# Attention heads on quarters of the array's rows, with the causal mask as a product of its own

**Profile.** One profiled execution on the slowest core, in us unless ns is written; L12 is line 12 of the kernel. 1 busy time (PEld: TensorE's weight loads), 2 busy tenths in 40 slices (PEclk: granted clock), 3 DMA queues, 4 the chain that ended last, 5 costly groups with the idle time before them and its releaser, 6 DMA issues. The chain is left out here.

```text
span 811.0 us, 14440 instructions
## 1 busy us (share of the span) xinstructions
PE 732.0 (90%) x4894; PEld 443.5 (55%) x4894; DVE 595.4 (73%) x1110; ACT 464.9 (57%) x800; POOL 264.7 (33%) x350
## 2 busy tenths in 40 slices
PE   7659699999999999999999889788899999999984
PEld 6326444344444444444444434267777888888773
DVE  7528679789999989989999676437277555886576
ACT  3222047777778787777777376615265666764231
POOL 6300013233332222323333112367006716611770
PEclk9869559999999999999999988979599999999997
DMA  6658203366544555442545000179146868863440
GB/s 215 178 107 220 69 1 75 79 186 171 134 135 151 157 170 176 117 125 77 132 110 146 3 25 19 62 226 316 59 131 213 262 196 234 255 204 127 116 131 27
DMA packets 78891, 112.30 MB, mean 138 GB/s; under 512 B 15780, under 2 KB 59620, under 8 KB 76708
## 3 DMA queue, kind: packets, MB, share of 16 engines
q1 hardware_dynamic: 68884, 81.67, 36.0%
q0 software_dynamic: 9280, 29.11, 10.8%
q10 hardware_dynamic: 656, 0.59, 0.4%
HBM read 59.92 MB, written 50.99 MB: 137 GB/s over the span
## 5 line engine op out<-in xcount | busy, mean ns | idle before, releaser
L823 ACT ACTIVATE probs<-psum 128x1024 f32<-128x1024 f32 (+3 forms) x384 | 290.2, 816 | 136.5 <-PE psum L1000 134.7
L1156 DVE TENSOR_REDUCE max_parts<-psum 128x8 f32<-128x1024 f32 (+2 forms) x192 | 235.2, 1225 | 67.8 <-PE psum L974 64.6
L1014 PE MATMUL psum<-probs,v_aug 128*32 128x512 f32 (+3 forms) x1536 | 170.3, 517 | 4.9 <-POOL probs L693 4.3
L693 POOL TENSOR_SCALAR_AFFINE_SELECT probs<-probs 128x512 f32<-128x512 f32 x128 | 82.6, 645 | 268.7 <-ACT probs L823 268.7
L1000 PE MATMUL psum<-qs,ks 64*128 64x512 f32 (+3 forms) x768 | 159.4, 414 | 3.7 <-ACT probs L823 3.4
L1000 PEld LDWEIGHTS psum<-qs,ks 64*128 64x128 f32 x768 | 74.7, 191 | 131.5 <-ACT probs L823 112.0
L1163 DVE TENSOR_REDUCE max_parts<-psum 128x1 f32<-128x512 f32 x192 | 130.5, 680 | 0.0
L974 PE MATMUL psum<-km,qs 64*128 64x128 f32 (+2 forms) x704 | 95.0, 342 | 37.3 <-DMA km<-k_parts 23.0
L1513 PE MATMUL psum<-w_all,v_aug 128*128 x376 | 101.0, 392 | 0.7 <-ACT v_aug L1378 0.6
L974 PEld LDWEIGHTS psum<-km,qs 64*128 64x128 f32 x704 | 59.3, 196 | 61.9 <-issue 23.6
L986 PE MATMUL psum<-km,qs 64*128 64x512 f32 x192 | 85.9, 447 | 0.2
(11 more groups left out here) (172 smaller groups left out, 826.2 us busy)
## 6 DMA issues: line engine op xcount, KB each, us to landing
v_aug<-x_sorted SPq DMA_DIRECT2D x94, 128.0 KB
y_sorted<-v_aug SPq DMA_DIRECT2D x94, 128.0 KB, 2.5
km<-k_parts SPq DMA_DIRECT2D x62, 160.0 KB
x_sorted<-g_rows POOLq DMA_DIRECT2D x6, 1536.0 KB, 9.5
y_sums<-g_sign SPq DMA_DIRECT2D x32, 256.0 KB, 4.9
qs<-q_parts SPq DMA_DIRECT2D x62, 128.0 KB
ks<-k_parts SPq DMA_DIRECT2D x64, 64.0 KB
w_all<-in_L_ffn_we_dram SPq DMA_DIRECT2D x16, 256.0 KB, 6.5
```

The costliest lines, as they stand in the source:

```text
L693: pool.affine_select(out=tile, in_=tile, compare_op=ALU.is_ge, fill=0.0, base=0, pattern=[[0, REP], [1, P]], channel_multiplier=-1).then_i ...
L823: act.activation(probs[s % (LAG + 1)][:, 2 * hh:2 * hh + 2, off:TT], psum[:, 2 * hh:2 * hh + 2, off:TT], ACT.Exp, scale=SCALE).then_inc(p_ ...
L1014: last = pe.matmul(bank[sum_bank][32 * h:32 * h + 32, off:TT], v_aug[:, group, c, :], probs[s % (LAG + 1)][:, h, off:TT], start=(c == 0), ...
L1156: dve.tensor_reduce(out=max_parts[:, :, h0:h1, slice(*tiles), slot], in_=psum[:, wide_bank:wide_bank + 2, :].rearrange("p a (s w) -> p (a ...
```

**Timings so far.**

- median of 3 runs: 809.96 us (808.83 to 812.81)
- profiled execution, its own time: 812.78 us
- its span in the trace: 811.0 us
- TensorE busy: 732.0 us (90%)
- VectorE busy: 595.4 us (73%)
- ScalarE busy: 464.9 us (57%)
- GpSimd busy: 264.7 us (33%)

**Task.**

```python
q = (x @ wq).reshape(bsz, seqlen, NH, HD).transpose(0, 2, 1, 3)     # NH = 32, HD = 8
k = (x @ wk).reshape(bsz, seqlen, NKV, HD).transpose(0, 2, 1, 3)    # NKV = 8
v = (x @ wv).reshape(bsz, seqlen, NKV, HD).transpose(0, 2, 1, 3)
k = jnp.repeat(k, rep, axis=1)                                      # rep = 4
v = jnp.repeat(v, rep, axis=1)
att = jnp.einsum('bhqd,bhkd->bhqk', q, k) / math.sqrt(HD)
mask = jnp.triu(jnp.ones((seqlen, seqlen), dtype=bool), k=1)
att = jax.nn.softmax(jnp.where(mask, -jnp.inf, att), axis=-1)
y = jnp.einsum('bhqk,bhkd->bhqd', att, v)
...
return y @ wo
```

**Patch.** Each of a group's four heads gets 32 partitions (`RG`), a quarter of the array's rows, of which 24 hold three products of parts (high x high, high x low, low x high) and two the row maxima; the product of the two low parts is gone. One key stack `ks` serves scores, wide and narrow products; `km` and its marks, and the repeated reload of marks into the query stack, are gone. The causal mask is added to the diagonal blocks of a wide product by one more product of constant tiles (`before` and `marks`) for each head. A wide product now takes one pair of heads, and the order of the pairs in the scores is chosen so that neighbours use different rows. Queries are stored to DRAM as three stacked parts.

```diff
-PROD = 4 * HD
+RG = P // REP
+PROD = 3 * HD
 STACK = PROD + 2
...
-WIDE = [(P, (0, 2), (0, 4, 2), 0, 0, True), (2 * P, (0, 2), (2, 3, 1), 0, 2, False),
...
-NARROW = [(hp, hh, i) for i in (5, 6, 7) for hh in range(2) for hp in range(2)]
+FORMS = [(P, (0, 8, 2), 0, True), (2 * P, (2, 7, 4), 2, False), (2 * P, (1, 6, 4), 0, True),
+         (4 * P, (3, 4, 1), 0, True), (4 * P, (4, 5, 1), 1, False), (4 * P, (7, 8, 1), 0, True)]
+WIDE = [(*form, hh) for form in FORMS for hh in (1, 0)]
+
+NARROW = [(hh, hp, i) for i in (5, 6, 7) for hp in range(2) for hh in range(2)]
...
-        def load_stacks(eng, group, hp):
-
-            buf, at = group % NBUF, 64 * hp
-            for a in range(2):
-                rows = slice(at + a * 2 * HD, at + (a + 1) * 2 * HD)
-                eng.dma_start(qs[buf][rows].bitcast(F32), q_dram[hp, group]).then_inc(stack_in[buf], 16)
-            if group >= NBUF:
-                eng.dma_start(qs[buf][at + PROD:at + STACK].bitcast(F32).rearrange("p h (n k) -> p (h n) k", k=P),
-                              before[at + PROD:at + STACK, :].unsqueeze(1).to_broadcast([2, REP // 2 * TC, P])).then_inc(stack_in[buf], 16)
-            load_keys(eng, group, hp, km, KM, stack_in)
...
+        def load_stacks(eng, group, heads):
 
             buf = group % NBUF
...
+            for h in heads:
+                rows = slice(RG * h, RG * h + PROD)
+                eng.dma_start(qs[buf][rows].bitcast(F32), q_dram[h % DC, group, :, h // DC, :]).then_inc(stack_in[buf], 16)
+                eng.dma_start(ks[buf][rows].bitcast(F32), k_dram[group]).then_inc(stack_in[buf], 16)
...
+        def heads(group, s, k):
+            units = pairs(group, s)
+            return (1 - WIDE[units[0] % NPAIR][-1] if len(units) else 0) ^ k
...
                     for m in range(DC):
                         sp.wait_ge(lo_done, QKV * (n - 1) + m + 2)
-                        for part in range(2):
-                            sp.dma_start(q_dram[m, gs, :, part, :, toks], q_parts[half][:, part, m, :].bitcast(F32))\
+                        for a, part in enumerate((0, 1, 0)):
+                            sp.dma_start(q_dram[m, gs, a * HD:(a + 1) * HD, :, toks], q_parts[half][:, part, m, :].bitcast(F32))\
                               .then_inc(qk_out[n - 1], 16)
```

In `wide` and `scores` on TensorE:

```diff
-                    for k, (hh, i) in enumerate(segments):
...
+                    for k, i in enumerate(tiles):
+
+                        at = (i + 1) * P - w if diagonal else i // 4 * TT if w < TT else 0
                         for hp in range(2):
-                            rows = slice(64 * hp, 64 * hp + 64)
-                            last = pe.matmul(bank[wide_bank + hp][:, k * w:(k + 1) * w], qs[buf][rows, hh, i * P:(i + 1) * P],
-                                             km[buf][rows, at:at + w], start=(k == 0), stop=(k == len(segments) - 1),
+                            h = 2 * hh + hp
+                            rows = slice(RG * h, RG * h + PROD)
+                            last = pe.matmul(bank[wide_bank + hp][:, k * w:(k + 1) * w], qs[buf][rows, i * P:(i + 1) * P],
+                                             ks[buf][rows, at:at + w], start=(k == 0),
+                                             stop=(k == len(tiles) - 1 and not diagonal), skip_group_check=True)
+                    if diagonal:
+                        for hp in range(2):
+                            h = 2 * hh + hp
+                            rows = slice(RG * h, RG * (h + 1))
+                            ends = bank[wide_bank + hp].rearrange("p (k w) -> p k w", w=w)[:, :, w - P:w]
+                            last = pe.matmul(ends, before[rows, :], marks[rows, 0:len(tiles), :], start=False, stop=True,
                                              skip_group_check=True)
                     last.then_inc(wide_full, 1)
...
-                def scores(group, s, hh):
+                def scores(group, s, k):
...
                     for hp in range(2):
-                        rows = slice(64 * hp, 64 * hp + 64)
-                        last = pe.matmul(bank[2 * hh + hp][:, off:TT], ks[buf][rows, c * P:(c + 1) * P],
-                                         qs[buf][rows, hh, half * TT + off:(half + 1) * TT],
+                        h = 2 * hh + hp
+                        rows = slice(RG * h, RG * h + STACK)
+                        last = pe.matmul(bank[2 * k + hp][:, off:TT], ks[buf][rows, c * P:(c + 1) * P],
+                                         qs[buf][rows, half * TT + off:(half + 1) * TT],
                                          start=True, stop=True)
                     last.then_inc(st_full, 1)
```

More of the change, by code:

```diff
@@ L45 @@
 LEAST = -3.0e38
-PROD = 4 * HD
+RG = P // REP
+PROD = 3 * HD
 STACK = PROD + 2
 SPAN, BEFORE, STEP, LATER = 4, 50, 33, 27
-assert SPAN * (P // 2 - PROD) == P
+assert SPAN * RG == P and STACK <= RG
 STEPS = [(0, c, c * P) for c in range(TC // 2)] + [(1, c, max(0, c - TC // 2) * P) for c in range(TC)]
 NSTEP = len(STEPS)
-WIDE = [(P, (0, 2), (0, 4, 2), 0, 0, True), (2 * P, (0, 2), (2, 3, 1), 0, 2, False),
[L63 to L67, removed]
-NARROW = [(hp, hh, i) for i in (5, 6, 7) for hh in range(2) for hp in range(2)]
+FORMS = [(P, (0, 8, 2), 0, True), (2 * P, (2, 7, 4), 2, False), (2 * P, (1, 6, 4), 0, True),
+         (4 * P, (3, 4, 1), 0, True), (4 * P, (4, 5, 1), 1, False), (4 * P, (7, 8, 1), 0, True)]
+WIDE = [(*form, hh) for form in FORMS for hh in (1, 0)]
+NARROW = [(hh, hp, i) for i in (5, 6, 7) for hp in range(2) for hh in range(2)]
 NPAIR = len(WIDE)
@@ L296, in block_kernel @@
         h_t = sb(whole, "h_t", [P, 2, DC, TT], F32)
-        KY, KX, KU, KM = 0, T, 2 * T, 2 * T + TT
-        qs, km = [None] * NBUF, [None] * NBUF
+        KM = DC * T + TT
+        hx = [sb(whole, f"hx{k}", [P, KM], F32R) for k in range(2)]
+        hy = [sb(whole, f"hy{k}", [P, DC, T], F32R) for k in range(2)]
         probs = [sb(whole, "probs0", [P, REP, TT], F32)]
-        for stack, k in ((whole, 0), (whole, 2), (attn, 1)):
-            qs[k] = sb(stack, f"qs{k}", [P, REP // 2, T], F32R)
-            km[k] = sb(stack, f"km{k}", [P, KM], F32R)
+        qs = [sb(attn, f"qs{k}", [P, T], F32R) for k in range(NBUF)]
         ks = [sb(attn, f"ks{k}", [P, T], F32R) for k in range(NBUF)]
[L310 to L314, removed]
-        l_sb = sb(attn, "l_sb", [P, T // 4], F32)
[L316 to L321, removed]
+        h2_hi = [hx[0][:, 0:DC * T].rearrange("p (c t) -> p c t", c=DC), hy[0]]
+        h2_lo = [hx[1][:, 0:DC * T].rearrange("p (c t) -> p c t", c=DC), hy[1]]
+        before = sb(attn, "before", [P, P], F32R)
+        marks = sb(attn, "marks", [P, TJ, P], F32R)
+        ones_at = h_t[:, 0, 0, 0:1]
+        l_sb = sb(attn, "l_sb", [P, T // 4], F32)
+        drawn = l_sb[:].rearrange("p (a k) -> p a k", a=2)
+        q_dram = nc.dram_tensor("q_parts", (DC, GROUPS, 3 * HD, REP // DC, T), F32, kind="Internal").ap()
+        k_dram = nc.dram_tensor("k_parts", (GROUPS, PROD, T), F32, kind="Internal").ap()
+        PASS_OUT = 16 * (3 * DC + 3)
         wq_sb = sb(pro, "wq_sb", [P, DC, NH * HD], F32)
@@ L352, in block_kernel @@
         x_s = [sem(f"x_loaded_{k}") for k in range(2 * B)]
-        ident_s, before_s, marks_s, kmark_s = sem("ident_ready"), sem("before_ready"), sem("marks_ready"), sem("km_marked")
-        ones_s, q_marked, v_ones, parts_set = sem("ks_ones"), sem("qs_marked"), sem("v_ones"), sem("max_parts_set")
+        ident_s, marks_s = sem("ident_ready"), sem("marks_ready")
+        ones_s, v_ones, parts_set = sem("ks_ones"), sem("v_ones"), sem("max_parts_set")
         c_silu, c_repd, gates_read, gate_mm, gate_made = sem("c_silu"), sem("c_repeated"), sem("gates_read"), sem("gate_mm"), sem("gate_made")
@@ L362, in block_kernel @@
         stack_in = [sem(f"stacks_loaded_{k}") for k in range(NBUF)]
-        ks_in = [sem(f"ks_loaded_{k}") for k in range(NBUF)]
-        FIRST_LOADS, LOADS, KS_LOADS = 16 * 8, 16 * 10, 16 * 4
+        LOADS = 16 * 2 * REP
         MODCOLS = [1, 0, 4, 3]
@@ L535, in qk_parts_out @@
                     sp.wait_ge(lo_done, QKV * (n - 1) + 1)
-                    for to, at, width in K_OUT[half]:
-                        sp.dma_start(k_dram[b * NKV * HD:(b + 1) * NKV * HD, :, to:to + width],
-                                     k_parts[:, half, :, at:at + width]).then_inc(qk_out[n - 1], 16)
+                    for a, part in enumerate((0, 0, 1)):
+                        sp.dma_start(k_dram[gs, a * HD:(a + 1) * HD, toks], k_parts[:, half, part, :]).then_inc(qk_out[n - 1], 16)
                     for m in range(DC):
                         sp.wait_ge(lo_done, QKV * (n - 1) + m + 2)
-                        for part in range(2):
-                            sp.dma_start(q_dram[m, gs, :, part, :, toks], q_parts[half][:, part, m, :].bitcast(F32))\
+                        for a, part in enumerate((0, 1, 0)):
+                            sp.dma_start(q_dram[m, gs, a * HD:(a + 1) * HD, :, toks], q_parts[half][:, part, m, :].bitcast(F32))\
```

(106 more changed lines are left out.)

22 lines of the change are left out of this document (1 added, 21 removed).

**Predicted.** The prediction took VectorE to pace attention, its 34.3 us of idle time bounding the gain. It summed 810 - 7 (key reloads) - 8 (side-by-side products) - 4 (first stacks) + 2 (query stores) = 793 us, and predicted 794 us, 778 to 814.

**After the run.** The edit cost 9.3% of the run time.

The changed kernel takes 886.62 us (median of 10 runs, 878.49 to 906.58) against 809.14 us before (median of 10 runs). The forecast was 794 us. Over the executions within 1.5% of the fastest the ratio is 1.093, with a 95% interval of 1.088 to 1.097; the profiled execution is longer than those. It took 900.08 us (span 898.3 us) at a mean granted clock of 0.761, where the others had 0.752 to 0.794: the same picture, but a larger loss (87.3 us between the two profiled spans, 77.5 us between the medians).

What follows compares the result with a forecast made beforehand.

Steps and rivals of the forecast that it cites:

- The step that failed: Attention, TensorE: a wide product beside the scores of the other two heads shortens a step by some 0.2 to 0.4 us.
- VectorE paces attention, and that its idle time bounds the gain: Attention: VectorE sets the pace; its 34.3 us idle ahead of wide maxima is about all the stage can give back.
- the reload of keys would no longer hold up the wide products (7 us): Attention: TensorE waits 7.5 us for reloaded keys; a group's loads shrink, about -7 us.
- a wide product can run beside the scores of the other two heads: Attention: quarters let these products overlap; counted -8 us, while ScalarE's 8 us on full steps stays.
- The way to slower that was named: Wide banks: mask product adds up to 0.23 us to a refill within 680 ns; 829 us; slower overall 0.17.
- a gain of 2 us was expected: Start of the kernel: about -4 us from smaller stacks and +2 from three more stores of queries.
- the stores, put at 2 us: Start: three more stores of queries ahead of the first wide product, at 2.63 / 4 us each, cost +2.
- where 4 were counted: Start: the first wide product waits 15.46 us for its stacks; 1,152 KB become 768 KB, about -4 us.

**Why the prediction was wrong.**

The forecast was 794 us, and the kernel took 886.6. The main cause is TensorE's granted clock. In attention it was 1.00 before and averaged 0.66 to 0.69 in the profiled execution of the changed kernel, which spent more than half of the stage at 1.2 GHz. Attention went from 429.3 to 513.3 us, 84.0 of the 87.3 us between the two profiled spans, with the same work on VectorE and ScalarE.

What lowered the clock is that each score, wide and narrow product now runs on 24 or 26 rows of the array instead of 64. Two runs show it from both sides. With the kernel before left as it was, but these products cut from 64 rows to 32, the clock was 0.50 in attention and the time 1,028.1 us. With the changed kernel left as it was, but its products widened to 32 rows by rows of zeros, the clock was 0.97 to 1.00 from 200 to 400 us and the time fell from 886.6 to between 807.4 and 856.8 us (four runs, median 815.6), shorter where the clock was higher. Both runs left out the subtraction of the maxima in the scores, and the clock fell in one and rose in the other, so that omission is not the cause; the exponentials of the second cost the same, 816 ns against 812. The rows of one product do not decide alone: 32 rows went with 0.50 where these products used at most two quarters at a time and with 0.97 to 1.00 where they ran side by side on four.

TensorE was not idle: it counts as busy 99.3 to 99.6% of the stage between 200 and 500 us, at a clock of 0.66 to 0.69. The Trainium skill, "TensorE: Matmul & The Clock Gate", section "What's actually happening", says that the gate goes by "how busy the PE has been recently". If busy means the busy time of this profile, the clock should have stayed up, and the measurement decides: equal busy time, fewer rows, half the clock. What exactly the gate goes by is not settled here.

Point by point:

- The step that failed is that side-by-side products shorten a step of TensorE by 0.2 to 0.4 us. It was worked out from products timed at a granted clock of 1.00, as if that clock were given; the sum had no term for the clock. In the changed kernel the untouched product with the values takes 1.07 us at one time and 1.94 us at another, and a step with full scores and 256 columns of values lasts 1.81 us at 2.4 GHz and 2.38 us at 1.2 GHz. Two such steps of the kernel before lasted 1.73 and 1.86 us, so no shortening shows at full clock either, where VectorE sets the length of a step; how much TensorE's part alone shrank, no run here isolates.
- That VectorE paces attention, and that its idle time bounds the gain, held only at full clock. In the changed kernel VectorE is busy 95% of the stretches at full clock; of those at 1.2 GHz it is busy 62%, and TensorE sets the pace. In the stage VectorE's wait ahead of the wide maxima rose from 34.3 to 105.7 us.
- That the reload of keys would no longer hold up the wide products (7 us) was right: the wait of 7.5 us does not appear after the change, nor in the run with rows padded to 32, at full clock.
- That a wide product can run beside the scores of the other two heads was right: they start at the same 350.50 us in the trace. Its worth was put at 8 us, without a working for that figure, beside 7 us for the reload; where the clock held, attention became somewhat shorter. With rows padded to 32, VectorE was busy 93.5% from 130 to 300 us (159.0 of 170 us) against 89.5% before (152.1), its wait ahead of the wide maxima was 25.9 us instead of 34.3, and attention took 424.7 us against 429.3, 4.6 us less where the two together were put at 15, although the clock slipped to 0.86 towards its end. Over the whole kernel no gain is shown: these runs took 807.4 us at the least, and the kernel before 802.9 to 812.4 us (median 810.6).
- The way to slower that was named, the mask product in the refill of the wide banks with 829 us, was not what happened. It has a cost that shows when nothing runs beside it: with the products on 64 rows again and the mask products kept, the kernel took 856.1 us at a clock of 1.00 from 200 to 500 us, and a masked wide product held up the scores behind it by 0.24 us more than one without. In that run products of 64 rows and of 32 follow each other. The Trainium skill, "TensorEngine Tiling (Array Packing)", section "Key Properties", says that a change of tiling mode drains the array. That fits the 0.24 us, but no run here takes the drain from the product's own time.
- At the start a gain of 2 us was expected and 2.8 us were lost. The term that was too small is the stores, put at 2 us: six of them took 6.86 us of the queue, 1.14 us each, where the price taken was 0.66 us each, and the loads that wait for them to land began 8.8 us later. The loads, which are smaller now, gave back 5.9 us, where 4 were counted.

Running side by side is not to blame. With the order changed so that the quarters hardly ran beside each other, the clock stayed at 0.50 in attention and the kernel took 1,067.7 us. Nor is more work a cure of itself: one more product of 512 columns on all 128 rows in each step, which stopped the narrow product from running beside the scores, gave 0.50 and 1,182.0 us.

Left open: why the clock swings between its two levels within a group, beyond what the trace shows (between 300 and 380 us it fell three times, each time behind steps whose products with the values are narrow, and rose three times behind full ones), and what it would take to hold it with rows padded to 32, since two of those four runs took 822.9 and 856.8 us at lower clocks. Padding with the maxima kept was not tried.

**What to carry to other kernels.**

A change that packs products onto fewer rows of the array can halve TensorE's clock although TensorE stays busy all the time, so a forecast from durations at full clock needs the lower clock as its first rival, with its price worked out: here every product cost up to twice as much. After such a change look at the granted clock by stretches before any wait, and time one product that was not touched. If the clock fell, try the same products on more rows, zeros included, and keep them side by side, before anything else: here a product of 512 columns took 0.79 us on 24 rows and 0.80 us on 128.

**What the runs showed of the hardware that was not expected.**

- The granted clock went from 1.00 to 0.50 when three of four kinds of products were cut from 64 rows to 32 with columns, order and count unchanged, and from 0.66 to 0.97 (300 to 400 us) when 24 and 26 rows became 32 by zeros.
- It did so with TensorE busy 97.5% and 100% in the first pair, and 99.6% and 98.4% in the second.
- With the same 24 and 26 rows, the clock averaged 0.68 from 130 to 500 us with the quarters side by side and stayed at 0.50 with them one after the other.
- Products on different quarters start at the same time at either clock: a wide product of two heads beside the scores of the other two at 350.50 us, at 2.4 GHz, and at 361.78 and 361.79 us, at 1.2 GHz.
- A product of 512 columns on one quarter takes as long as one on all rows: 0.79 and 0.80 us at 1.2 GHz.
